# A decoder kernel in eight groups: finer input loads, another order of the pieces on every engine, two padding pairs fewer

**Profile.** The page is one execution under the profiler, slowest core; times in us unless marked ns, Lnnn a source line. Parts: engine busy times, 40 slices in busy tenths (PEclk is TensorE's granted clock), DMA queues, the critical chain, the costliest instruction groups (busy, mean ns, idle before and its releaser), DMA issues.

```text
span 145.0 us, 4022 instructions
## 1 busy us (share of the span) xinstructions
PE 137.3 (95%) x1290; PEld 115.8 (80%) x1296; DVE 115.2 (79%) x414; ACT 105.4 (73%) x256; POOL 87.1 (60%) x160
## 2 busy tenths in 40 slices
PE   7999999999999999999999999999999999998871
PEld 7888778798798788879988998799799886885460
DVE  0275671899697797989979989999999899996561
ACT  0638589876539589986688997999891765938960
POOL 3030321957749878069655475977378897956650
PEclk9999999999999999999999999999999999999996
DMA  4999700000000000000001000100100010010102
GB/s 134 297 354 421 314 5 0 7 2 0 5 0 7 0 0 0 5 2 0 5 2 36 5 0 0 38 5 0 36 5 0 5 36 2 5 36 0 36 7 72
DMA packets 4197, 6.82 MB, mean 47 GB/s; under 512 B 592, under 2 KB 2768, under 8 KB 4176
## 3 DMA queue, kind: packets, MB, share of 16 engines
q1 hardware_dynamic: 3312, 5.90, 11.4%
q10 hardware_dynamic: 864, 0.66, 1.5%
HBM read 5.51 MB, written 1.05 MB: 45 GB/s over the span
## 4 chain that ended last, share of the span: by engine, by line
PE 66%; POOL 17%; issue 12%; DVE 3%; POOLq 1%; ACT 0%; DVEq 0%
PE bankB L289 20%; PE bankS L289 14%; PE bankK L289 11%; PE bankC L289 8%; PE bankD L289 7%; PE bankS L396 4%; POOL t_x3b L1077 3%; POOL t_rstd L1012 3%; POOL t_tr L1034 2%; POOL t_t L1071 2%; POOL t_t L1065 2%; PE bankC L296 1%; PE bankB L296 1%; POOL t_tr L1029 1%; POOL t_x1b L1049 1%
## 5 line engine op out<-in xcount | busy, mean ns | idle before, releaser
L1012 POOL TENSOR_TENSOR t_rstd<-t_mv,t_mhalf 128x2 f32<-128x2 f32 x32 | 22.2, 699 | 18.0 <-DVE t_mv L552 17.6
L289 PE MATMUL bankB<-t_w,t_hT 128*128 128x128 f32 x128 | 17.0, 276 | 0.0
L289 PEld LDWEIGHTS bankB<-t_w,t_hT 128*128 128x128 f32 x128 | 16.0, 192 | 0.3
L1043 POOL TENSOR_TENSOR t_x<-t_att,t_x 128x256 f32<-128x256 f32 x8 | 5.9, 743 | 16.2 <-DVE t_att L646 16.2
L545 DVE BATCH_NORM_STATS2 t_stats<-t_x 128x6 f32<-128x128 f32 x64 | 14.8, 278 | 1.0 <-POOL t_x L1043 0.7
L289 PE MATMUL bankB<-t_xnT,t_w 128*128 128x256 f32 x64 | 15.5, 386 | 0.0
L910 ACT ACTIVATE t_hT<-bankB,t_b 128x256 f32<-128x256 f32 x32 | 13.2, 474 | 1.8 <-PE bankB L289 1.7
L876 ACT ACTIVATE t_prob<-t_prob,t_rstd 128x512 f32<-128x512 f32 x16 | 10.7, 715 | 4.8 <-DVE t_prob L633 4.2
L289 PEld LDWEIGHTS bankS<-t_vbd,t_probT 128*64 128x64 f32 x256 | 11.9, 137 | 2.4 <-issue 1.6
L289 PE MATMUL bankS<-t_vbd,t_probT 128*64 128x34 f32 x256 | 13.1, 227 | 0.1
L627 DVE TENSOR_REDUCE t_mx<-bankS 128x8 f32<-128x512 f32 x16 | 10.3, 685 | 3.5 <-PE bankS L289 3.5
(11 more groups left out here) (154 smaller groups left out, 368.2 us busy)
## 6 DMA issues: line engine op xcount, KB each, us to landing
out<-t_res SPq DMA_DIRECT2D x8, 128.0 KB, 1.7
t_ctx<-in_ctxT SPq DMA_DIRECT2D x1, 640.0 KB, 7.5
t_xT<-in_xT SPq DMA_DIRECT2D x1, 640.0 KB, 8.7
t_x<-in_x SPq DMA_DIRECT2D x1, 640.0 KB, 10.5
t_w<-in_w SPq DMA_DIRECT2D x2, 256.0 KB, 6.6
t_rows<-in_rows SPq DMA_DIRECT2D x1, 448.0 KB, 10.9
t_watt<-in_watt ACTq DMA_DIRECT2D x2, 128.0 KB, 5.3
t_ctx<-in_ctxT SPq DMA_DIRECT2D x1, 256.0 KB, 5.4
```

The lines of the kernel that those rows point to most:

```text
L289: return nc.tensor.matmul(out_, lhsT, rhs, start=start, stop=stop)
L1012: Q.tensor_tensor(rstd[n][g][:, :].unsqueeze(2), mv[n][g][:, :, 1:2], mhalf[:, 0:T].unsqueeze(2), ALU.pow).then_inc(root_ready[n], 1)
```

**Old kernel.**

| | value |
|---|---|
| median of 3 runs | 146.42 us (146.19 to 146.78) |
| the profiled execution | 146.77 us, span 145.0 us |
| granted TensorE clock, mean | 0.992 |
| TensorE busy | 137.3 us (95%) |
| VectorE busy | 115.2 us (79%) |
| ScalarE busy | 105.4 us (73%) |
| GpSimd busy | 87.1 us (60%) |
| chain that ended last, by engine | TensorE 66%, GpSimd 17%, issue 12%, VectorE 3% |

**Task.**

```python
def layernorm(x): return (x - mean(x)) / sqrt(var(x) + 1e-5)

# layer 0: eight heads of 16, queries from x, keys and values from ctx (64 tokens of a sequence)
n = layernorm(x)
x = x + tanh(g_xattn[0]) * attention(n @ Wq.T, ctx @ Wk.T, ctx @ Wv.T)   # softmax
n = layernorm(x)
y = relu(n @ w1 + b1) @ w2 + b2                 # expert 0 only
x = x + tanh(g_ffn[0]) * (layernorm(n + y) * gamma + beta)
# layer 1: one head of 128, rotary with a scale, decay mask, no softmax
n = layernorm(x)
x = x + tanh(g_xattn[1]) * ((xpos(n @ Wq) @ xpos(ctx @ Wk).T * decay_mask) @ (ctx @ Wv))
n = layernorm(x)
h = gelu(bitlinear(n, w1, b1))                  # ternary weights, activations rounded to 8 bits
x = x + tanh(g_ffn[1]) * bitlinear(h, w2, b2)
```

**Patch.** The inputs come in four parts instead of three (group 0; group 1; groups 2 and 3; groups 4 to 7), and the loads are issued in another order: the context and xT of group 1 go ahead of x of group 0, and the three loads of groups 2 and 3 go ahead of the feed-forward weights. TensorE's order has five early padding pieces instead of seven, and 16 late ones as before. The centring of the second attention's query weights (s_center1) moves ahead of the first scores, the place where w_pad.4 stood. All four orders are rearranged in many places from the start to the end; no other piece is added or dropped. The heads of the four strings and the rest of the diff:

```diff
--- before.py
+++ after.py
 PE_ORDER = (
-    "w_pad.0 w_pad.1 w_pad.2 w_pad.3 s_center.0 k_kq.0 w_pad.4 a_s.0 k_vv.0 w_pad.5 k_kq.1 k_kq.2 a_pt0.0 s_center1.0 "
-    "a_pt1.0 a_pv0.0 a_pv1.0 k_kk.0 k_vv.1 a_s.1 k_kq.3 w_pad.6 k_vv.2 s_center2.0 a_pt0.1 k_kk.1 a_pt1.1 b_t.0 a_pv0.1 "
-    "a_pv1.1 s_vmean.0 b_up.0 a_s.2 k_kk.2 b_down.0 a_pt0.2 b_t.1 a_pt1.2 k_vv.3 a_pv0.2 a_pv1.2 c_t.0 b_up.1 a_s.3 k_kk.3 "
-    "c_qq.0 b_down.1 c_s.0 a_pt0.3 k_kq.4 a_pt1.3 c_o.0 b_t.2 a_pv0.3 a_pv1.3 b_up.2 a_s.4 c_t.1 k_vv.4 d_t4.0 b_down.2 "
...
+    "w_pad.0 w_pad.1 w_pad.2 w_pad.3 s_center.0 k_kq.0 s_center1.0 a_s.0 k_vv.0 w_pad.4 k_kq.1 k_kq.2 a_pt0.0 a_pt1.0 "
+    "k_kk.0 a_pv0.0 a_pv1.0 k_vv.1 a_s.1 s_center2.0 k_vv.2 b_t.0 k_kk.1 a_pt0.1 k_kq.3 a_pt1.1 a_pv0.1 a_pv1.1 b_up.0 "
+    "a_s.2 b_down.0 b_t.1 k_vv.3 a_pt0.2 k_kk.2 s_vmean.0 a_pt1.2 a_pv0.2 a_pv1.2 c_t.0 b_up.1 a_s.3 k_kk.3 c_qq.0 b_down.1 "
+    "c_s.0 a_pt0.3 k_kq.4 b_t.2 a_pt1.3 c_o.0 a_pv0.3 a_pv1.3 k_vv.4 b_up.2 a_s.4 b_down.2 c_t.1 d_t4.0 k_kk.4 c_qq.1 "
...
 DVE_ORDER = (
-    "s_wqc.0 k_q0.0 a_stat.0 a_aggr.0 a_max.0 a_shift.0 s_id.0 a_stat.1 s_vsum.0 a_rs.0 a_att.0 a_aggr.1 k_kk.0 a_stat.2 "
-    "b_stat1.0 a_max.1 a_shift.1 b_aggr1.0 a_rs.1 a_aggr.2 a_att.1 a_stat.3 s_vscale.0 b_stat1.1 b_aggr1.1 s_vq1.0 a_max.2 "
-    "a_shift.2 s_vq2.0 b_stat2.0 a_aggr.3 b_aggr2.0 k_kk.1 b_u.0 b_x2.0 a_stat.4 c_stat3.0 c_aggr3.0 a_aggr.4 a_rs.2 "
...
+    "s_wqc.0 k_q0.0 a_stat.0 a_stat.1 a_aggr.0 a_max.0 a_shift.0 a_aggr.1 a_stat.2 a_aggr.2 a_stat.3 s_vsum.0 a_aggr.3 "
+    "k_kk.0 s_id.0 a_rs.0 a_att.0 b_stat1.0 b_aggr1.0 a_max.1 a_shift.1 a_rs.1 s_mask.0 a_stat.4 a_att.1 b_stat1.1 k_kk.1 "
+    "a_stat.5 b_aggr1.1 a_max.2 a_shift.2 b_stat2.0 b_aggr2.0 s_vscale.0 b_u.0 b_x2.0 a_aggr.4 k_kk.2 a_stat.6 a_rs.2 "
+    "a_att.2 s_vq1.0 b_stat1.2 b_aggr1.2 a_max.3 c_stat3.0 c_qq.0 a_shift.3 k_kk.3 b_stat2.1 b_aggr2.1 c_mask.0 b_u.1 "
...
 ACT_ORDER = (
-    "s_loads.0 s_loads1.0 s_gates.0 k_kbd.0 s_wv.0 k_v.0 a_exp.0 a_pt0.0 a_pt1.0 k_v1.0 k_kbd.1 k_qT.1 k_v1.1 s_wqc1.0 "
-    "k_qT.2 k_kbd.2 k_v.1 k_qT.3 a_exp.1 b_norm1.0 a_pt0.1 k_v1.2 a_pt1.1 s_w1.0 b_xnt.0 k_v.2 b_relu01.0 b_relu23.0 "
-    "k_kbd.3 b_norm1.1 a_exp.2 a_pt0.2 b_xnt.1 a_pt1.2 k_v.3 c_xt.0 k_v1.3 b_relu01.1 b_relu23.1 a_exp.3 a_pt0.3 b_norm1.2 "
...
+    "s_loads.0 s_loads1.0 k_kbd.0 s_gates.0 s_wv.0 k_v.0 a_exp.0 k_v1.0 a_pt0.0 k_qT.1 a_pt1.0 k_kbd.1 k_qT.2 k_v.1 "
+    "s_wqc1.0 k_kbd.2 k_v1.1 b_norm1.0 s_w1.0 a_exp.1 a_pt0.1 k_v1.2 a_pt1.1 b_xnt.0 k_qT.3 k_kbd.3 b_relu01.0 b_relu23.0 "
+    "k_v.2 b_norm1.1 a_exp.2 a_pt0.2 a_pt1.2 b_xnt.1 k_v1.3 k_v.3 b_relu01.1 c_xt.0 b_relu23.1 b_norm1.2 a_exp.3 a_pt0.3 "
...
 POOL_ORDER = (
-    "s_fill.0 s_vbd.0 a_pow.0 s_vbd.1 a_x1.0 a_pow.1 b_pow1.0 s_vbd.2 a_x1.1 s_rows.0 b_pow1.1 b_x1b.0 a_pow.2 k_k1.0 "
-    "b_pow2.0 s_vbd.3 a_pow.3 b_x1b.1 a_x1.2 k_k1.1 a_pow.4 k_k1.2 c_q1.0 s_vbd.4 b_pow1.2 b_pow2.1 c_pow3.0 s_fill2.0 "
...
+    "s_fill.0 s_vbd.0 a_pow.0 a_pow.1 s_vbd.1 a_pow.2 a_x1.0 s_vbd.2 b_pow1.0 k_k1.0 a_x1.1 s_rows.0 b_pow1.1 k_k1.1 "
+    "a_pow.3 s_vbd.3 b_x1b.0 b_pow2.0 a_x1.2 b_x1b.1 b_pow1.2 s_vbd.4 c_q1.0 k_k1.2 b_pow2.1 c_pow3.0 s_fill2.0 a_pow.4 "
+    "a_x1.3 d_xc.0 d_pow4.0 d_t4.0 b_x1b.2 b_pow1.3 c_q1.1 b_pow2.2 a_x1.4 a_pow.5 c_pow3.1 d_x3b.0 d_x3b.1 s_vbd.5 a_pow.6 "
...
@@ -213,7 +213,7 @@
             "ld_const ld_const1 ld_lead ld_cq ld_wkk ld_wv ld_wq1 ld_ffn0 ld_ffn1 ld_rows wv_ready q0_done q0_ready")
         t5_ready = sems("t5_ready0 t5_ready1")
         stored = sems("stored0 stored1")
-        ld_x, ld_xT, ld_ctx = [[sem(f"{n}{j}") for j in range(3)] for n in ("ld_x", "ld_xT", "ld_ctx")]
+        ld_x, ld_xT, ld_ctx = [[sem(f"{n}{j}") for j in range(4)] for n in ("ld_x", "ld_xT", "ld_ctx")]
         filled, id_ready, gates_ready, ggated, centered, wqc_ready, vsum_ready, vmean_ready, vinv_ready, vstep_ready, vq1, vq2, vq_ready, maskg_ready, vbd_zero, vbd_filled = sems(
             "filled id_ready gates_ready ggated centered wqc_ready vsum_ready vmean_ready vinv_ready vstep_ready vq1 vq2 vq_ready maskg_ready vbd_zero vbd_filled")
         st_done, mv_ready, root_ready = [[sem(f"{what}{n}") for n in range(5)] for what in ("st", "mv", "root")]
@@ -235,10 +235,10 @@
         block = stack.enter_context(nc.Block())
 
 
-        PARTS = (0, 1, 3, G)
+        PARTS = (0, 1, 2, 4, G)
 
         def part(g):
-            return 0 if g < PARTS[1] else 1 if g < PARTS[2] else 2
+            return max(j for j in range(len(PARTS) - 1) if g >= PARTS[j])
 
         def run(order, pieces):
             for token in order.split():
@@ -262,20 +262,28 @@
                 a, b = PARTS[j], PARTS[j + 1]
                 sp.dma_start(dst[:, a:b], src[:, a:b]).then_inc(semaphore[j], 16)
 
+            def load_ctx(j):
+
+                a, b = PARTS[j] - 1, PARTS[j + 1] - 1
+                sp.dma_start(ctx[:, a:b], ctxT_in[:, a:b]).then_inc(ld_ctx[j], 16)
+
             sp.dma_start(lead[:, :], lead_in).then_inc(ld_lead, 16)
             load(xT, xT_in, 0, ld_xT)
+            load_ctx(1)
+            load(xT, xT_in, 1, ld_xT)
             load(x, x_in, 0, ld_x)
-            sp.dma_start(ctx[:, 0:PARTS[2] - 1], ctxT_in[:, 0:PARTS[2] - 1]).then_inc(ld_ctx[1], 16)
-            load(xT, xT_in, 1, ld_xT)
             sp.dma_start(watt[:, W_KK:W_KK + 2, :], watt_in[:, W_KK:W_KK + 2, :]).then_inc(ld_wkk, 16)
             load(x, x_in, 1, ld_x)
+            load_ctx(2)
+            load(xT, xT_in, 2, ld_xT)
+            load(x, x_in, 2, ld_x)
             sp.dma_start(w1[:, :], w1_in).then_inc(ld_ffn0, 16)
             sp.dma_start(w2[:, :, :], w2_in).then_inc(ld_ffn0, 16)
             sp.dma_start(v1f[:, :], v1_in).then_inc(ld_ffn1, 16)
             sp.dma_start(v2f[:, :], v2_in).then_inc(ld_ffn1, 16)
-            sp.dma_start(ctx[:, PARTS[2] - 1:], ctxT_in[:, PARTS[2] - 1:]).then_inc(ld_ctx[2], 16)
-            load(xT, xT_in, 2, ld_xT)
-            load(x, x_in, 2, ld_x)
+            load_ctx(3)
+            load(xT, xT_in, 3, ld_xT)
+            load(x, x_in, 3, ld_x)
             sp.dma_start(rows[:, :], rows_in).then_inc(ld_rows, 16)
             for g in range(G):
                 sp.wait_ge(res_ready, T * g + T)
```

**Predicted.** TensorE was taken to set the pace where the change acts, with VectorE as full later. Saving 0.87 us, giving back about 0.4 in front, the rest neutral: 146.42 - 0.5 = 145.9 us, range 144.7 to 147.2.

**Outcome.** Run time went up by 4.0%.

The changed kernel takes 152.32 us (151.35 to 153.37, six runs) against 146.66 us before (six runs): a ratio of 1.0395, 95% interval 1.0367 to 1.0422, so 5.66 us slower by the medians. The profiled execution took 153.37 us, span 151.6 us; it is the longest of the six, so its stretches add up to somewhat more than the medians.

The account below looks back on a forecast made before the run.

Parts of the forecast that it names:

- TensorE sets the pace early, and later VectorE is as full.: TensorE busy 9.91 of 10 us from 10 to 20; from 100 to 120 us VectorE 19.14 of 20, TensorE 19.61.
- Two pads fewer save 0.87 us.: TensorE's early order: two pads of four instructions removed, each about 0.44 us, together 0.87 us saved.
- The centring waits for its weights and makes the first scores 0.5 to 1 us late.: Ahead of the first scores: 0.43 us of centring waits for weights landing near 7.9 to 8.3; scores 0.5 to 1 us late.
- bad case, The strongest way to the other side: Ahead of the first scores: weight arrives after 8.3 us, gap costs over 1.5 us, late sums add theirs; 147.4 us.
- The late sums of the feed-forward weights put the second scores at 17.1 us.: VectorE before the first softmax reciprocal: later loads end the sums near 15.2, second scores near 17.1 against 16.73.
- The rest of the reordering is neutral.: All other moves in the engine orders, start to end: taken as neither gain nor loss.

**Why the prediction was wrong.**

The forecast was 145.9 us, slightly faster; measured were 152.32 us, 5.66 us slower. **The main cause: one piece of TensorE's order, the centring of the second query weights, was put in front of the first scores, where its weights had not landed. TensorE stood idle for about 2 us, and from about a microsecond after that ran at half its clock for more than six.** With that one piece moved in the kernel before, in the place of a padding pair that was itself worth nothing, the time was 151.61 us against 146.87 us, 4.7 us more. In the changed kernel the piece shares the loss with a second one, the masking of the first keys behind ScalarE's table load, since each of the two alone left TensorE idle long enough for the clock to fall (4.0 us in the kernel before with the centring moved, 1.84 us in the changed kernel with the centring put back): with the centring put back the changed kernel took 151.01 us, with both put back 149.20 us, 3.1 of the 5.66 us less. The other 2.5 us belong to the rest of the change: by the traces 1.8 us behind the second scores and 0.8 us in front of them.

- *TensorE sets the pace early, and later VectorE is as full.* Right. From 10 to 20 us TensorE stayed 9.9 us busy in both kernels, but after the change at 0.66 of its clock on average.
- *Two pads fewer save 0.87 us.* Wrong in size. Without these two pads alone the kernel took 146.42 us against 146.64, ratio 0.9984 (0.9966 to 1.0003). The prediction saw that the first pad filled a wait and still added its 0.44 us to the sum, with the centring to fill its place; the second pad gave 0.08 us where it stood. The sum did not follow from its own steps either: with the second scores put 0.4 us late by VectorE's sums, nothing saved ahead of them counts, and what was left to take off was the second pad, 0.44 us, so the steps as written give about 146.4 us and not 145.9.
- *The centring waits for its weights and makes the first scores 0.5 to 1 us late.* This is the step that failed. The mechanism was right, its size was not: the scores came 2.34 us late (9.62 against 7.28), as the weights were waited for until 8.99, 6.4 us after issue. The landing was worked out from 5.3 us, the median over two loads, and then shortened by 0.5 us because fewer bytes are issued ahead. But the trace of the kernel before gives the two apart, 4.3 us for the earlier and 6.3 us for the later, which is the one that the centring needs: 2.61 and 6.3 are 8.9, and less the same 0.5 us still 8.4, past the 8.3 that the prediction set as the condition of its bad case. The shortening as such is not refuted: this load landed 5.3 to 6.3 us after its issue in the five traces with the new loads, and 6.3 to 7.4 us after it in the three with the old ones.
- *Nothing was said of the clock.* The larger omission. The granted clock was 1.00 until about 1 us after TensorE resumed, then 0.50 (1.2 GHz) from about 10.1 to 16.9 us, then 1.00 again (2.4 GHz). With five pads in the idle stretch the clock stayed at 1.00 and the time fell from 152.32 to 150.08 us; the centring came only half a microsecond earlier, at 8.48. The pads had been counted as removable work; in a gap of this length they gave back more than they cost. The Trainium skill, page "TensorE: Matmul & The Clock Gate", section "What's actually happening", says that the array's clock is gated by how busy it has been, with the two rates that this trace shows. By that rule pads in the gap keep the clock up, and with the five pads it stayed at 1.00.
- *The late sums of the feed-forward weights put the second scores at 17.1 us.* Not what bound the changed kernel, where the scores chain itself was later. In the changed kernel with the centring and the table load put back, the path was the predicted one, through the sums, the rotation, the identity, the reciprocal and the product, but the sums started at 14.54 us, on the arrival of their weights, instead of about 13.8, and the second scores at 17.56, 0.8 us later than before; the prediction had 0.4. It also passed over group 1's statistics, which with an x that lands near 9.4 us stand ahead of the first maxima; they held up TensorE's product for the reciprocal nearly as long. The new loads alone, under the old orders, cost nothing: 146.82 against 146.64 us.
- *ScalarE's order was not read.* The first keys are now masked ahead of the tanh of the gates, so the table load (1.28 us) runs behind the arrival of the keys instead of in idle time. In the changed kernel the later weights hid it; with the centring put back it was the wait that counted (1.84 us, and half the clock again), and putting the tanh of the gates ahead of the masking again as well brought 151.01 to 149.20 us. The Trainium skill, page "ScalarE: Activation LUTs", section "What ACT_TABLE_LOAD costs", gives about 1283 ns for the load itself; this trace agrees, with 1.28 us.
- *The rest of the reordering is neutral.* Wrong by 1.8 us. From the second scores to the last product, all four traces with the new orders took 126.79 to 126.82 us, and all four with the old ones 124.96 to 125.05, whatever had happened in front and whichever loads were used. So it belongs to the orders, as far as the traces go: the new orders were not run with the old loads. A reading, not tested: between the seventh and the eighth scores the new order of TensorE has one more feed-forward product and one more up-projection and one query product less, and the way grew from 16.4 to 18.0 us; the way from the eighth scores to the last product stayed at 49.8 us, where VectorE was 43 to 44 us busy. Which of the four orders is to blame stays open.
- *The strongest way to the other side, 147.4 us, by a weight that arrives after 8.3 us.* This is what happened, and it was priced without the clock: 1.5 us for a gap that cost 4.7 us where the centring alone was moved, and 3.1 us in the changed kernel together with the late masking of the keys.

The account by the two profiled executions, 6.6 us apart: 2.34 us late first scores, 2.48 us more from the first to the second scores (11.93 against 9.45; with the clock kept it was 9.03), 1.79 us behind them.

**What to carry to other kernels.**

Before moving work that reads a load ahead of a critical piece, find when that very load lands, not the median of its group, and leave room for its spread. A trace tells it even where nothing waited: here 6.3 us from issue to landing for a load whose group had a median of 5.3, read by the line that issues it. Padding in front of critical work is to be judged by the idle time that it covers: removing it may give nothing, while a gap of 2 us in its place cost here the gap and 2.9 us more by the half clock behind it (11.93 against 9.03 us from the first to the second scores, by one trace each). When a piece in front is put back and the time hardly moves, look for the next wait that it had hidden.

**What the runs showed of the hardware.**

- An idle stretch of TensorE of 1.84 to 2.1 us, in the first ten microseconds, was enough to bring the granted clock from 1.00 to 0.50; one of 0.61 us was not, and neither was one of 0.92 us at 12.8 us in the changed kernel with centring and table load put back. The fall came about a microsecond after the work had resumed in two traces, and 1.7 us into the idle time in the one whose wait lasted 4.0 us.
- Half clock lasted 6.8 us with the 2.1 us wait, 3.4 us with the 1.84 us wait and 10.2 us with the 4.0 us wait. TensorE was shown nearly fully busy in it, but for the first 2.3 us of the last, which were still wait.
- At the start the clock row says 1.00 while the durations say otherwise: the first 16 instructions of pads took 3.79 us in the traces before and after, where four took 0.44 us later on. When this slow start ended differed: the product of the first keys, two instructions, took 1.06 us in the traces before and after, and 0.60 us in those with only two pads gone and with only the centring moved.
- With the same loads in the same order, x of group 0 was waited for until 7.72, 8.06, 8.40, 8.60 and 8.74 us in five traces of kernels that differ in their engines' orders. In the same traces the later weight load landed 5.3, 5.6, 6.0, 6.2 and 6.3 us after its issue, and in the three traces with the old loads 6.3, 6.8 and 7.4 us. In this stretch, where the DMA share stands near 1.00, a landing varied by about a microsecond from trace to trace, and with it what a piece placed right behind it costs.
